# Adding two experts' rows by fetch, addition and store instead of an accumulating store and a final copy

## The edit

The state-space stage stores its rows straight into `out`, the spare rows and their zeroing go, and padding slots get places from 4096 up, which the bounds check of the indirect transfers skips. GpSimd fetches a tile's rows from `out` once the tile before has landed, multiplies, adds the fetched rows, and stores the result back without accumulation. The copy at the end goes. The stages' functions are renamed and called from `combine`, in the same order.

```diff
-            pool.iota(empty[:, :, D].bitcast(I32), pattern=[[P, S // P]], base=0, channel_multiplier=1).then_inc(s_zero, 1)
+            pool.iota(empty[:, :, D].bitcast(I32), pattern=[[P, S // P]], base=NTOK, channel_multiplier=1).then_inc(s_zero, 1)
...
+        sums = sb("sums", [P, NS, D])
...
+        def fetched(t):
+
+            return 16 * sum(parts(k) for k in range(t + 1))
+
+        def fetch(pool, t):
+            i = t % 2
+            pool.wait_ge(s_place, t + 1)
+            if t >= 1:
+                pool.wait_ge(y_out[1 - i], landed(t + 1))
+            for s in range(parts(t)):
+                pool.indirect_dma_start(sums[:, s, :], None, out[:, :], bass.IndirectOffsetOnAxis(ap=place[i][:, s:s + 1], axis=0),
+                                        bounds_check=NTOK - 1, oob_is_err=False).then_inc(got, 16)
+
         def weigh(pool, t):
             i, n = t % 2, parts(t)
             pool.wait_ge(s_y, t + (Y0 + 1))
             pool.wait_ge(s_share, 3 * t + (W0 + 3))
-            pool.wait_ge(s_place, t + 1)
             pool.tensor_tensor(yo[i][:, 0:n], yo[i][:, 0:n], share[i][:, 0:n].to_broadcast([P, n, D]), ALU.mult).then_inc(s_yw, 1)
-            pool.wait_ge(s_yw, t + 1)
-            if t >= 1:
-                pool.wait_ge(y_out[1 - i], landed(t + 1))
+            pool.wait_ge(s_yw, YW0 + 2 * t + 2)
+            pool.wait_ge(got, fetched(t))
+            pool.tensor_tensor(yo[i][:, 0:n], yo[i][:, 0:n], sums[:, 0:n], ALU.add).then_inc(s_yw, 1)
+            pool.wait_ge(s_yw, YW0 + 2 * t + 3)
             for s in range(n):
-                pool.indirect_dma_start(dram["mo"][:, :], bass.IndirectOffsetOnAxis(ap=place[i][:, s:s + 1], axis=0),
-                                        yo[i][:, s, :], None, compute_op=ALU.add).then_inc(y_out[i], 16)
+                pool.indirect_dma_start(out[:, :], bass.IndirectOffsetOnAxis(ap=place[i][:, s:s + 1], axis=0), yo[i][:, s, :], None,
+                                        bounds_check=NTOK - 1, oob_is_err=False).then_inc(y_out[i], 16)
...
             for t in range(NT):
                 i, n = t % 2, parts(t)
+                if t >= 1:
+                    fetch(pool, t - 1)
                 own = xg[i][:, 0:n, D + 3:D + 4]
...
                 if t >= 1:
                     weigh(pool, t - 1)
+            fetch(pool, NT - 1)
             weigh(pool, NT - 1)
...
 def combine(nc, dram, out):
-            sp.dma_start(out.rearrange("(p n) d -> p (n d)", p=P),
-                         dram["mo"][T:, :].rearrange("(p n) d -> p (n d)", p=P)).then_inc(out_done, 16)
...
+    dram["mo"] = out
+    gated_layer(nc, dram)
+    state_space(nc, dram)
+    expert_layer(nc, dram, out)
```

More of the change, by code:

```diff
@@ L103, in shared, with gated_layer @@
     dram["mo_rows"] = passed.enter_context(nc.sbuf_tensor("m_mo", [P, 2, D], F32))
-def layer0(nc, dram):
+def gated_layer(nc, dram):
     shared(nc, dram)
@@ L308, in _ @@
             sp_.wait_ge(s_zero, 2)
-            sp_.dma_start(dram["mo"][0:S, :].rearrange("(s p) d -> p s d", p=P),
-                          empty[:, :, 0:D]).then_inc(zero_out, 16)
             for t in range(NFILL):
@@ L344, in _ @@
             store(NCH - 1)
-            sp_.wait_ge(zero_out, 16 * (NFILL + 1))
+            sp_.wait_ge(zero_out, 16 * NFILL)
             for s in (x1p_out, xn1_out, xrT_out):
@@ L1064, with state_space @@
 NV1 = _at
-def mamba(nc, dram):
+def state_space(nc, dram):
     HALF = KE // 2
@@ L1287, in store_rows @@
                 wait_drained(sp, f"O{j}", p)
-                at = T + p * T + 2 * j * P
+                at = p * T + 2 * j * P
                 sp.dma_start(dram["mo"][at:at + 2 * P, :].rearrange("(s p) d -> p s d", p=P), mo[:]).then_inc(mo_out, 16)
@@ L1340, in _ @@
             wait_drained(sp, "O0", NCH - 1)
-            at = T + NTOK - T
+            at = NTOK - T
             sp.dma_start(dram["mo"][at:at + 2 * P, :].rearrange("(s p) d -> p s d", p=P), mo[:]).then_inc(mo_out, 16)
             wait_drained(sp, "O1", NCH - 1)
-            at = T + NTOK - 2 * P
+            at = NTOK - 2 * P
             sp.dma_start(dram["mo"][at:at + 2 * P, :].rearrange("(s p) d -> p s d", p=P), mo2).then_inc(mo_out, 16)
@@ L1366, in _ @@
                       allow_small_or_imprecise_dtypes=True).then_inc(s_c0, 1)
-            pool.iota(ext[:, :, 0].bitcast(I32), pattern=[[P, NJ]], base=T, channel_multiplier=1).then_inc(s_c0, 1)
+            pool.iota(ext[:, :, 0].bitcast(I32), pattern=[[P, NJ]], base=0, channel_multiplier=1).then_inc(s_c0, 1)
             pool.iota(io_t, pattern=[[1, NBIG]], base=0, channel_multiplier=0,
@@ L2002, in _ @@
                 piece(g, NCH - 1)
-def routing(nc, dram):
-    pass
 D_STEPS = 3 + 6 + 1 + NE + 28
@@ L2013, with expert_layer @@
 SPLITS = 2 * PAIRS
-def experts(nc, dram):
+def expert_layer(nc, dram, out):
     dram["passed"].close()
@@ L2028, in experts @@
         LAG, RING = 3, 5
+        YW0 = 3
         TURN_AT, ROWS_AT = 2, 4
@@ L2052, in experts @@
         share = [sb(f"share{i}", [P, NS, 1]) for i in range(2)]
-        tex_in, s_id = sem("tex_in"), sem("id")
+        tex_in = sem("tex_in")
         s_place, s_share, s_yw = sem("place"), sem("share"), sem("yw")
+        got = sem("got")
         w_in = [sem(f"w_in{i}") for i in range(2)]
@@ L2105, in weigh @@
             pool.wait_ge(s_share, 3 * t + (W0 + 3))
-            pool.wait_ge(s_place, t + 1)
             pool.tensor_tensor(yo[i][:, 0:n], yo[i][:, 0:n], share[i][:, 0:n].to_broadcast([P, n, D]), ALU.mult).then_inc(s_yw, 1)
-            pool.wait_ge(s_yw, t + 1)
-            if t >= 1:
-                pool.wait_ge(y_out[1 - i], landed(t + 1))
+            pool.wait_ge(s_yw, YW0 + 2 * t + 2)
+            pool.wait_ge(got, fetched(t))
+            pool.tensor_tensor(yo[i][:, 0:n], yo[i][:, 0:n], sums[:, 0:n], ALU.add).then_inc(s_yw, 1)
+            pool.wait_ge(s_yw, YW0 + 2 * t + 3)
             for s in range(n):
-                pool.indirect_dma_start(dram["mo"][:, :], bass.IndirectOffsetOnAxis(ap=place[i][:, s:s + 1], axis=0),
-                                        yo[i][:, s, :], None, compute_op=ALU.add).then_inc(y_out[i], 16)
+                pool.indirect_dma_start(out[:, :], bass.IndirectOffsetOnAxis(ap=place[i][:, s:s + 1], axis=0), yo[i][:, s, :], None,
+                                        bounds_check=NTOK - 1, oob_is_err=False).then_inc(y_out[i], 16)
         @block.gpsimd
         def _(pool):
-            identity(pool, ident, s_id)
+            identity(pool, ident, s_yw)
             pool.wait_ge(tex_in, 32)
-            pool.tensor_copy(texf[:, :, 0], texb[:]).then_inc(s_id, 1)
-            pool.wait_ge(s_id, 3)
+            pool.tensor_copy(texf[:, :, 0], texb[:]).then_inc(s_yw, 1)
+            pool.wait_ge(s_yw, YW0)
+            pool.memset(sums[:], 0.0).then_inc(s_yw, 1)
+            pool.wait_ge(s_yw, YW0 + 1)
             for t in range(NT):
                 i, n = t % 2, parts(t)
+                if t >= 1:
+                    fetch(pool, t - 1)
                 own = xg[i][:, 0:n, D + 3:D + 4]
@@ L2372, in _ @@
             mm = pe.matmul
-            pe.wait_ge(s_id, 2)
+            pe.wait_ge(s_yw, 2)
             def turn(t, g, i, n=NS):
@@ L2457, in _, with layer0, routing, mamba @@
                 small_second(b)
-def combine(nc, dram, out):
[L2462 to L2467, removed]
-            sp.dma_start(out.rearrange("(p n) d -> p (n d)", p=P),
-                         dram["mo"][T:, :].rearrange("(p n) d -> p (n d)", p=P)).then_inc(out_done, 16)
-            sp.wait_ge(out_done, 16)
+def layer0(nc, dram):
+    pass
+def routing(nc, dram):
+    pass
+def mamba(nc, dram):
+    pass
+def experts(nc, dram):
+    pass
+def combine(nc, dram, out):
+    dram["mo"] = out
+    gated_layer(nc, dram)
+    state_space(nc, dram)
+    expert_layer(nc, dram, out)
 def kernel(**inputs):
```

## What the kernel has to compute

```python
x = x + _L0_attn_ref(xn, ...) + _L0_ffn_ref(xn, ...)
xn = _layernorm(x, axis=-1)
x = x + _L1_attn_ref(xn, ...) + _L1_ffn_ref(xn, ...)
...
def _L1_ffn_ref(x, gate_w, gate_b, w1, b1, w2, b2):
    weights, indices = jax.lax.top_k(gate_logits, TOP_K)      # 2 of 8 experts
    weights = jax.nn.softmax(weights, axis=-1)
    h = jnp.einsum('bsd,edh->ebsh', x, w1) + b1[:, None, None, :]
    xh, gh = jnp.split(h, 2, axis=-1)
    act = jax.nn.silu(gh) * xh
    out_e = jnp.einsum('ebsf,efd->ebsd', act, w2) + b2[:, None, None, :]
    ...
    return jnp.sum(sel * weights[..., None], axis=2)
```

## The kernel as it stood

| what | value |
|---|---|
| median of three runs | 2338.77 us |
| the profiled execution | 2336.43 us |
| its span | 2334.7 us |
| TensorE (PE) busy | 2037.2 us, 87% |
| VectorE (DVE) busy | 1832.8 us, 79% |
| ScalarE (ACT) busy | 1363.3 us, 58% |
| GpSimd (POOL) busy | 1117.4 us, 48% |
| accumulating stores, L2112 | 71, mean 2002 ns of GpSimd each |

### Profiler output for the unedited kernel

How to read it: one execution, slowest core, us unless ns; L and a number is a source line. 1 busy time by engine, 2 the same in 40 slices (tenths; PEclk the granted TensorE clock), 3 DMA queues, 4 the chain that set the end, 5 groups by cost and what they waited for, 6 DMA issues and landing times. The chain is left out here.

```text
span 2334.7 us, 36824 instructions
## 1 busy us (share of the span) xinstructions
PE 2037.2 (87%) x11867; PEld 1650.0 (71%) x11868; DVE 1832.8 (79%) x2448; ACT 1363.3 (58%) x2431; POOL 1117.4 (48%) x750
## 2 busy tenths in 40 slices
PE   7999999999777888888787878766799999999985
PEld 5888788887534555555564546554699999999985
DVE  6666666666588999999999999998488888888621
ACT  7435554456346676666767676743477776666421
POOL 0101110100067989797989898984034344344331
PEclk9999999999887898989797989676799999999998
DMA  9010101102122231323232313132466666766586
GB/s 289 28 46 27 45 18 45 45 27 71 63 76 93 79 121 64 122 79 114 87 114 86 114 68 121 68 124 91 185 206 231 220 201 211 239 203 210 188 295 216
DMA packets 106874, 287.68 MB, mean 123 GB/s; under 512 B 20902, under 2 KB 82998, under 8 KB 87638
## 3 DMA queue, kind: packets, MB, share of 16 engines
q1 hardware_dynamic: 93478, 268.61, 32.2%
q0 software_dynamic: 13296, 17.83, 3.8%
HBM read 241.76 MB, written 48.84 MB: 124 GB/s over the span
## 5 line engine op out<-in xcount | busy, mean ns | idle before, releaser
L1433 POOL TENSOR_TENSOR m_work<-m_ux,m_bb 128x1024 f32<-128x1024 f32 x256 | 604.0, 2373 | 74.3 <-DVE m_hh L1842 65.0
L1645 ACT ACTIVATE m_da<-m_dl,m_A 128x512 f32<-128x512 f32 (+1 forms) x512 | 332.0, 681 | 185.7 <-DVE m_hh L1842 184.6
L1852 DVE TENSOR_TENSOR m_work<-m_hh,m_cb 128x1024 f32<-128x1024 f32 x256 | 312.6, 1221 | 43.5 <-PE m_cb L1971 22.6
L1997 PEld LDWEIGHTS m_y<-m_ident,m_work 128*128 128x128 f32 x2048 | 292.7, 163 | 56.4 <-issue 39.3
L1997 PE MATMUL m_y<-m_ident,m_work 128*128 128x128 f32 x2048 | 326.3, 312 | 1.2 <-DVE m_work L1852 1.2
L1842 DVE TENSOR_TENSOR_SCAN m_hh<-m_da,m_carry,m_work 128x1024 f32<-128x1024 f32 x128 | 299.9, 2343 | 6.1 <-ACT m_work L1656 5.9
L1842 DVE TENSOR_TENSOR_SCAN m_hh<-m_da,m_work 128x1024 f32<-128x1024 f32 x128 | 292.1, 2282 | 8.7 <-ACT m_carry L1666 8.7
L2395 PE MATMUL e_h<-e_xTh,e_w1h 128*128 128x256 f32 x992 | 282.3, 285 | 10.0 <-DVE e_ac L2324 5.1
L2395 PE MATMUL e_h<-e_xTl,e_w1h 128*128 128x256 f32 x992 | 278.9, 281 | 0.0
L2395 PE MATMUL e_h<-e_xTh,e_w1l 128*128 128x256 f32 x992 | 278.8, 281 | 0.0
L363 POOL TENSOR_TENSOR small<-mv,eps_ln 128x4 f32<-128x4 f32 x16 | 3.2, 199 | 525.5 <-DVE mv L543 525.5
(11 more groups left out here) (377 smaller groups left out, 5044.8 us busy)
## 6 DMA issues: line engine op xcount, KB each, us to landing
m_bb<-scratch_bT SPq DMA_DIRECT2D x64, 1024.0 KB, 4.7
m_first<-in_w SPq DMA_DIRECT2D x20, 2048.0 KB, 8.4
e_w<-in_w SPq DMA_DIRECT2D x20, 2048.0 KB, 8.3
m_first<-in_w SPq DMA_DIRECT2D x20, 1024.0 KB, 10.9
e_w<-in_w SPq DMA_DIRECT2D x20, 1024.0 KB, 10.9
scratch_rec<-empty SPq DMA_DIRECT2D x35, 260.0 KB, 7.0
e_xg<-scratch_rec SPq DMA_DIRECT2D x31, 260.0 KB, 2.7
e_b<-in_b SPq DMA_DIRECT2D x40, 128.0 KB, 3.0
```

Source lines behind the costliest of these rows:

```text
L1433: pool.tensor_tensor(bx[:, u % NB], ux[:, cols], slot.to_broadcast([P, HALF, T]), ALU.mult).then_inc(s_bx, 1)
L1645: act.activation(da[u % NA][:, i, i:T], dl[q % 2][:, e, i:T], ACT.Exp, scale=A[:, at:at + 1]).then_inc(s_exp, 1)
L1852: dve.tensor_tensor(hc[:, u % 4], hh[:, u % 2], cb[:].rearrange("p (o t) -> p o t", o=1).to_broadcast([P, HALF, T]), ALU.mult).then_inc(s_ ...
L1997: last = mm(y[:, s, i * P:(i + 1) * P], hc[:, u % 4, i, s * P:(s + 1) * P], ident[:], is_transpose=True, start=False, stop=(n % NST == NST ...
```

## Timing with the edit

New time over old: 1.0051, so slower.

The change made the kernel slower: 2352.68 us (median of six runs, 2350.17 to 2355.25) against 2339.36 us for the kernel before in the same comparison, a ratio of 1.0051 with a 95% interval of 1.0036 to 1.0066. The profiled execution after has a span of 2352.1 us against 2334.7.

What follows compares the result with a forecast made beforehand. TensorE was to keep setting the expert stage's pace, its body unmoved; without the copy the last store lands at 2320.1 and the end is 2320.5, 14.2 less than 2334.7, so 2324.6 us on the median, range 2319 to 2333.

Steps and rivals of the forecast that it cites:

- The gain at the end: End of the kernel: without the 15.0 us copy, the span ends at 2320.5, 14.2 us less than 2334.7.
- The price of a plain store: Expert stage: a plain indirect store holds GpSimd 1.0 us and lands after 2.7, as in rows 2.
- The sum: Big tile on GpSimd: stores 4.0, fetches the same, addition about 1.2, two gaps of 0.3; 9.8 of 17.9 us.
- even 3 us more for each pair under load fits: Big tiles: each pair of stores or fetches could take 3 us more and still fit the 17.9 us turn.
- the slack: GpSimd's loop in big tiles: it waits 1.95 us for VectorE's rows; 9.8 us of work fits a 17.9 us turn.
- The fetches: Big tiles: a pair of fetches costs the same as a pair of plain stores, 4.0 us.
- The strongest way to the other side: Big tiles: loaded fetches and stores take 12.8 us a pair, turn 27.4 us, time about 2620; slower given 0.08.
- The small tiles: Small tiles have 10.8 us between products and need about 9.2, with 1.3 us allowed on each 2.7.

## Looking back

### Why the prediction was wrong

The forecast was 2324.6 us, 14.2 less than before; the time is 2352.68 against 2339.36, 0.5% more. The main cause: the fetch was put into a closed chain that was already as long as TensorE's own turn or a little longer. The chain goes from the shares (GpSimd's small products that end the use of a tile's rows) to the load of the next rows, then in the same queue to the next tile's 3 MB of weights, whose traffic sets when the stores land, and from the landing over the fetch back to the shares. Its longest link, the landing of the stores under the weights' traffic, did not shrink as forecast. A turn, from one product of GpSimd to the next, went from 17.4 to 18.07 us in the 256-slot tiles (+19.1 us over 28 turns), the stretch of the 128-slot tiles took 11.6 us more, and the end without the copy gave 16.0 us back. Three runs show it. With place and share computed ahead of the fetch, and nothing else moved, a turn of the big tiles took 17.14 us and TensorE's 19 us of stalls for rows were gone (the whole kernel took 2334.98 us against 2334.36 for the kernel before). With plain stores and neither fetch nor addition, a turn took 17.16 us. With the kernel as changed but a twelfth of the weights loaded from the third tile on, the wait for a pair of stores fell from 7.7 to 2.3 us, turns to 17.2 us, and the time to 2304.82 us.

- **The gain at the end was right.** The copy was seen as 15 us on the path, and the end of the kernel as 14.2 us earlier. The tail from the last product to the end fell from 22.86 to 6.85 us. With accumulating stores straight into the output and no copy the kernel took 2318.94 us against 2334.36, ratio 0.9923: that is the gain the forecast looked for, without the fetch.
- **The price of a plain store was taken from a quiet stage.** The sum gave a pair of stores 4.0 us, 7 with an allowance, from a store of the state-space stage that lands in 2.7 us. In the big tiles a pair took 10.2 us (2068.49 to 2078.69). The 2.7 was true where nothing else moves: 3.1 us at the very end, 3.3 behind the second store with the weights cut to a twelfth. The step that failed is "even 3 us more for each pair under load fits": it was 6.2 us more for the stores, with the weights in flight, and it did not fit, for the reasons under the slack below. The forecast gave the accumulation the blame for most of 12.8 us; taking it away alone, in the kernel without a fetch, moved the wait from 7.8 to 5.3 us. The trace of the kernel before had the answer: where no weights were in flight, at 2174.72 us, its accumulating pair landed 3.9 us behind the second issue; with them 9.8 (median).
- **The fetches were priced well.** A pair of them was given 4.0 us; in the big tiles each lands 2.9 us after its issue (median), a pair in about 4.3, probably since they start when the weights are in. In the small tiles those that met the weights took 4.0 to 6.6 us. The strongest way to the other side named the loaded landings, rightly, but gave them to the fetches too and came to 2620 us. That the run with the weights ahead of the rows took 2619.32 us is chance: its cause is the late rows, issued behind a wait for VectorE and landing 10.7 us after their issue.
- **The slack was read off the wrong wait.** GpSimd's 1.95 us of waiting for VectorE's rows and a turn of 17.9 us were taken as room for 9.8 us of work. The price alone would not have turned the forecast: with the measured 10.2 and 4.3 us its own sum is 16.3 of 17.9. But that sum left out the product, place and share, 2.2 us, with which GpSimd's loop fills the turn (part of the fetch's landing runs beside them), and it compared with the wrong turn. TensorE's own turn is 17.17 us, and from the thirteenth turn on the kernel before mostly alternated between 17.1 and 17.9, 17.6 on average: its chain of shares, row load, weights, landing and shares took about 0.2 + 4.0 + 11.9 + 1.9 = 18.0 us every other time (16.6 between, with a landing of 10.5) and already bound. The wait for VectorE was the tail of a delay that the same chain had caused in TensorE. The prediction followed only GpSimd's order and never asked who waits for `share`. SyncE does: for 324.0 us from 1700 to 2190 before, and the weights stand in its queue behind the rows.
- **The small tiles were to need 9.2 of 10.8 us.** The stretch that holds them took 12.3 a turn on average, where the kernel before took 11.3: in each turn a store or a fetch meets the weights and takes 4 to 10 us from its issue in place of about 3. Without fetch and addition, and also with them and a twelfth of the weights, single turns there were 10.8 us again, TensorE's own.

The late shares feed themselves: they hold back the weights' load, which then falls on the stores, which then land late. With the shares early the weights were issued 4.5 us ahead of the first store rather than 0.5 behind it, and the stores landed 5.9 us after the second issue, not 8.7. The landing follows the weights' issue and not the rows': with the weights ahead of the rows in the queue the rows were late, and the stores still landed 6.3 us after the second issue. How much of the shorter turn is due to it, and how much to the earlier rows by themselves, stays open, since that kernel took 2619.32 us for its late rows.

Of why the stores and the weights land together, the Trainium skill, "DMA: Bandwidth & Descriptors", section "Queues, rings and completion order", says that a DMA engine works its queues in turn and that the increment which reports a landing is written only after every earlier write of that DMA engine, whatever queue it came from. The landings here fit it: 9.8 to 12.4 us (medians) behind the weights' issue, with the second store issued 1.1 to 6.1 us behind it. No run here tells that rule from plain sharing of the bandwidth.

### What to carry to other kernels

Before work goes into a helper engine's loop, list who waits for each of its products, down to the queue that issues loads: here a few microseconds ahead of a release made every turn of the kernel longer, and in the big tiles the same instructions a few lines later cost nothing. Price a small transfer from rows with the same big transfers beside it, not from a quiet stage. And where turns alternate between two lengths, as the 17.1 and 17.9 us here, ask first whether the longer one is a chain that already binds before it is taken for room.

### What the runs showed of the hardware

- A pair of plain indirect stores of 128 rows each lands 3.3 us after the second issue with almost no traffic beside it and 5.9 to 8.7 us (medians) with 3 MB of weights in flight: 8.7 where the weights were issued 1.1 us ahead of the second store, 5.9 to 6.4 where they were issued 4.6 to 6.1 us ahead. An accumulating pair lands 3.9 us after it with no weights in flight and 9.8 (median) with them.
- Issue order in one queue matters for a small load: 260 KB of rows landed in 2.7 us when issued 4 us ahead of 3 MB and in 10.7 us when issued 0.6 us behind them.
- An indirect store in the big tiles holds GpSimd 1.0 to 1.6 us in the plain form and 1.6 to 2.6 us in the accumulating form. With the same destination and bounds check in both, the two stores of a pair held it 1.58 and 0.98 us plain and 2.14 and 1.57 us accumulating (medians), so 0.6 us of each is the accumulation.
